# First hop of a graph network: the node rows of the last 848 edges fetched by SyncE instead of GpSimd

## What was changed

SyncE loads the source numbers of the last 848 edges (round 48) into SBUF. At the start of each of its rounds it issues 20 plain transfers, until all 848 are out: it loads 16 numbers at a time into registers, and each transfer copies one row of `f_tab`, at the address in a register, to its place in `g_all`. GpSimd gathers only rounds 0 to 47. VectorE zeroes the last two tiles of `g_all` at the start and waits for all rows before the norm of round 48.

```diff
+LAST = (NI - 1) * ITE
+EDGES_SP = E - LAST
+BATCH = 16
+EACH = 20
...
                 sp.dma_start(dstn[full:NC, 0:E - full * CHUNK], dst[full * CHUNK:E].rearrange("(c e) -> c e", c=1)).then_inc(d_loaded, 16)
+                sp.dma_start(src_r[:, :], src[LAST:E].rearrange("(o e) -> o e", o=1)).then_inc(s_loaded, 16)
+                sp.wait_ge(s_loaded, 16)
+                numbers = [sp.alloc_register(f"source{k}") for k in range(BATCH)]
+                done = 0
+
+                def gather_rows(first, many):
+
+                    for e in range(first, first + many):
+                        if e % BATCH == 0:
+                            sp.load(numbers, src_r[0:1, e:e + BATCH])
+                        row = sp.snap(numbers[e % BATCH], min_val=0, max_val=N - 1)
+                        t, p = LAST // P + e // P, e % P
+                        sp.dma_start(g_all[p:p + 1, t, :], f_tab[bass.ds(row, 1), :]).then_inc(rows_full, 16)
+
                 for i in range(NI + 1):
+                    if done < EDGES_SP:
+                        many = min(EACH, EDGES_SP - done)
+                        gather_rows(done, many)
+                        done += many
                     if i < NI:
                         if i >= 2:
                             sp.wait_ge(acc_done, i - 1)
...
-                for i in range(NI):
+                for i in range(NI - 1):
                     if i >= RING:
                         pool.wait_ge(g_full[i % RING], 16 * T * (i // RING))
                     pool.sem_inc(pool_gate, 1)
...
+                nc.vector.memset(g_all[:, E // P:NTL, :], 0.0)
...
                 def norm(i):
-                    dve.wait_ge(g_full[i % RING], 16 * T * (i // RING + 1))
+                    if i < NI - 1:
+                        dve.wait_ge(g_full[i % RING], 16 * T * (i // RING + 1))
+                    else:
+                        dve.wait_ge(rows_full, 16 * EDGES_SP)
```

More of the change, by code:

```diff
@@ L42 @@
 AHEAD = 3
+LAST = (NI - 1) * ITE
+EDGES_SP = E - LAST
+BATCH = 16
+EACH = 20
+assert EDGES_SP % BATCH == 0
 RING = 4
@@ L108, in gnn_program @@
             need = hsb("need", [1, NT], i32)
-            first_hop(nc, gate, pool_gate, dst, w1l, b1, w1r, w2l, b2, w2r, ones3, w1, b1c, w2g, w2n, b2r, f_tab, a_tab, keep_d, ident, epsc, src_t, need, x_all, g_all, stage_all, ag_all, rc_all)
+            first_hop(nc, gate, pool_gate, src, dst, w1l, b1, w1r, w2l, b2, w2r, ones3, w1, b1c, w2g, w2n, b2r, f_tab, a_tab, keep_d, ident, epsc, src_t, need, x_all, g_all, stage_all, ag_all, rc_all)
             hop_and_nodes(nc, gate, pool_gate, x, f_tab, a_tab, ag_tab, keep_d, out, ident, epsc, ones3, w1, b1c, w2g, w2n, b2r,
@@ L681, in _, with first_hop @@
                         difference(g)
-def first_hop(nc, gate, pool_gate, dst, w1l, b1, w1r, w2l, b2, w2r, ones3, w1, b1c, w2g, w2n, b2r, f_tab, a_tab, keep_d, ident, epsc, src_t, need, x_all, g_all, stage_all, ag_all, rc_all):
+def first_hop(nc, gate, pool_gate, src, dst, w1l, b1, w1r, w2l, b2, w2r, ones3, w1, b1c, w2g, w2n, b2r, f_tab, a_tab, keep_d, ident, epsc, src_t, need, x_all, g_all, stage_all, ag_all, rc_all):
     ctx = ExitStack()
@@ L698, in first_hop @@
         dstn = sb("h1_dst", [NC, CHUNK], i32)
+        src_r = sb("h1_src", [1, EDGES_SP], i32)
         until = sb("h1_until", [NC, NT], i32)
@@ L708, in first_hop @@
         g_full = [sem(f"h1_g_full{k}") for k in range(RING)]
+        s_loaded, rows_full = sem("h1_s_loaded"), sem("h1_rows_full")
         keep_full = [sem(f"h1_keep_full{k}") for k in range(2)]
```

## The program it belongs to

```python
h = jnp.maximum(_layernorm(x, axis=-1), 0.0)
x = x + _L0_gnn_ref(h, edge_attr_16, W_msg, b_msg, W_attn, b_attn, src, dst)
h = jnp.maximum(_layernorm(x, axis=-1), 0.0)
x = x + _L1_gnn_ref(h, edge_index, W1_l, b1, W1_r, W2_l, b2, W2_r)

def _sage_conv(x, edge_index, W_l, b, W_r, num_nodes):
    src, dst = (edge_index[0], edge_index[1])
    msg_sum = jax.ops.segment_sum(x[src], dst, num_segments=num_nodes)
    deg = jax.ops.segment_sum(jnp.ones((edge_index.shape[1],), x.dtype), dst, num_segments=num_nodes)
    agg = msg_sum / jnp.maximum(deg, 1.0)[:, None]
    return agg @ W_l + b + x @ W_r
```

## Where the time went without the edit

| what | value |
|---|---|
| median time, 3 runs | 2861.75 us (2860.95 to 2863.45) |
| the profiled execution's own time | 2857.45 us |
| its span | 2855.7 us |
| GpSimd busy | 2162.5 us (76%) |
| TensorE matmul busy | 1834.3 us (64%) |
| VectorE busy | 1783.8 us (62%) |
| gathers of the first hop (L756), 392 | 380.0 us busy, 119.8 us idle before them |
| gathers of the second hop (L1019), 392 | 369.9 us busy, 133.7 us idle before them |
| SyncE waiting for VectorE's means at L744 | 462.8 us in 49 waits |

### Its profile

The page is one execution under the profiler, slowest core; times in us unless marked ns, Lnnn a source line. Parts: engine busy times, 40 slices in busy tenths (PEclk is TensorE's granted clock), DMA queues, the critical chain, the costliest instruction groups (busy, mean ns, idle before and its releaser), DMA issues. The chain is left out here.

```text
span 2855.7 us, 24132 instructions
## 1 busy us (share of the span) xinstructions
PE 1834.3 (64%) x6020; PEld 1033.8 (36%) x6020; DVE 1783.8 (62%) x2581; ACT 994.3 (35%) x2075; POOL 2162.5 (76%) x2166
## 2 busy tenths in 40 slices
PE   4999999999999999981222222366666534334444
PEld 1554544544544545541111111233333322222222
DVE  6999999999999999984555544322222222222222
ACT  3666666666666666650000000000000001111111
POOL 6788888888888888756777777677777777777772
PEclk9999999999999999999999999856565655555555
DMA  5321111111111111101111121110111012232221
GB/s 182 99 78 43 31 31 31 31 28 26 31 31 31 31 23 30 30 11 17 21 21 20 20 21 20 30 14 14 13 14 13 13 36 76 69 87 72 75 74 47
DMA packets 194027, 113.26 MB, mean 40 GB/s; under 512 B 137893, under 2 KB 171562, under 8 KB 192866
## 3 DMA queue, kind: packets, MB, share of 16 engines
q1 hardware_dynamic: 130078, 91.68, 12.0%
q0 software_dynamic: 62720, 19.79, 6.2%
q10 hardware_dynamic: 1092, 0.24, 0.0%
HBM read 72.02 MB, written 39.52 MB: 39 GB/s over the span
## 5 line engine op out<-in xcount | busy, mean ns | idle before, releaser
L1032 POOL DMA_INDIRECT ag_tab<-ag_all,row_t x392 | 388.5, 991 | 119.5 <-issue 118.9
L1019 POOL DMA_INDIRECT stage_all<-a_tab,g_all x392 | 369.9, 944 | 133.7 <-issue 133.7
L756 POOL DMA_INDIRECT g_all<-f_tab,src_t x392 | 380.0, 969 | 119.8 <-issue 119.8
L395 POOL DMA_INDIRECT f_tab<-f_all,row_t x392 | 391.4, 998 | 93.1 <-issue 71.1
L380 POOL DMA_INDIRECT x_all<-in_x,src_t x384 | 370.6, 965 | 120.0 <-issue 114.5
L526 PE MATMUL p_e<-rows,wts 17*128 17x512 f32 x392 | 403.0, 1129 | 66.8 <-ACT al L456 66.8
L521 PE MATMUL p_hb<-rows,wts 16*128 16x512 f32 x392 | 404.5, 1133 | 1.4 <-ACT rows L440 0.8
L530 PE MATMUL p_wm<-rows,wts 17*128 17x512 f32 x392 | 401.4, 1125 | 2.4 <-DVE e L587 2.4
L540 PEld LDWEIGHTS p_f<-out_sum,ratio 128*128 128x128 f32 x1568 | 341.8, 331 | 153.3 <-issue 153.3
L540 PE MATMUL p_f<-out_sum,ratio 128*128 128x16 f32 x1568 | 352.3, 376 | 8.8 <-ACT f_all L474 7.0
L1169 DVE TENSOR_TENSOR_SCAN h_acc<-h_keep,h_acc,h_two 16x1024 f32<-16x1024 f32 x49 | 114.4, 2334 | 319.6 <-PE h_two L1102 319.6
(11 more groups left out here) (128 smaller groups left out, 3189.6 us busy)
## 6 DMA issues: line engine op xcount, KB each, us to landing
mask_b<-mask_d SPq DMA_DIRECT2D x49, 512.0 KB, 4.1
ag_tab<-zeros SPq DMA_DIRECT2D x8, 1568.0 KB
x_all<-ag_tab SPq DMA_DIRECT2D x23, 512.0 KB, 4.2
f_tab<-none_rows SPq DMA_DIRECT2D x8, 833.0 KB, 8.7
x_all<-in_x,src_t POOLq DMA_INDIRECT x392, 2.4
f_tab<-f_all,row_t POOLq DMA_INDIRECT x392, 2.2
g_all<-f_tab,src_t POOLq DMA_INDIRECT x392, 2.5
stage_all<-a_tab,g_all POOLq DMA_INDIRECT x392, 2.3
```

Source lines behind the costliest of these rows:

```text
L395: pool.indirect_dma_start(f_tab, bass.IndirectOffsetOnAxis(ap=row_t[:, k:k + 1], axis=0), f_all[:, k, :], None) \
L756: pool.indirect_dma_start(g_all[:, k, :], None, f_tab[0:N, :], bass.IndirectOffsetOnAxis(ap=src_t[:, k:k + 1], axis=0)) \
L1019: pool.indirect_dma_start(stage_all[:, k, F:LK], None, a_tab, bass.IndirectOffsetOnAxis(ap=g_all[:, k, F:XW].bitcast(i32), axis=0)) \
L1032: pool.indirect_dma_start(ag_tab, bass.IndirectOffsetOnAxis(ap=row_t[:, k:k + 1], axis=0), ag_all[:, k, :], None) \
```

## On the chip

Change in run time: +1.1%.

The changed kernel takes 2894.23 us (median of 4 runs, 2892.95 to 2897.3), the kernel before 2861.94 us (4 runs, 2860.95 to 2863.45; the first three gave the 2861.75 us above). The ratio is 1.0113, with a 95% interval of 1.0097 to 1.0129: 32.3 us slower.

What follows compares the result with a forecast made beforehand. GpSimd's gathers, 10.2 us a round, set the first hop before; SyncE at 10.9 us becomes the pace. 0.7 x 43 adds 30 us, less 2.2 gained, giving about 2890 us, range 2857 to 3000 us.

Steps and rivals of the forecast that it cites:

- The gain is small, since VectorE's rounds bind as soon as the gathers do not: End of the first hop: eight gathers, 10.2 us, leave GpSimd, but VectorE's sequential rounds let only 2.2 us be gained.
- A row costs SyncE 0.42 us with its address arithmetic: SyncE's rounds: each one-row transfer estimated at 0.42 us including address arithmetic, 8.4 us for the 20 of a round.
- its upper value of 0.43 us: SyncE's row estimate: a one-partition transfer with another right ahead took 0.43 us, the upper of two values around 0.42 us.
- A load of 16 registers costs about 1.3 us: SyncE's rounds: a load taken as twice one register's 0.66 us; with 1.25 loads a round, 1.6 us entered the sum.
- A round of SyncE takes 10.9 us: First hop: rows 8.4, register loads 1.6, keep load and store 0.9 us make 10.9 us against GpSimd's 10.2.
- The lag grows while rows are left: 30 us: First hop: scans wait for SyncE's keep loads, losing 0.7 us in each of 43 rounds, 30 us, never recovered meanwhile.

## Looking back

### Why the prediction was right

The main cause: in the first hop SyncE needs 10.98 us for a round with 20 rows, more than the 10.2 us in which GpSimd gathers in the kernel before, and the scans wait for keep loads that SyncE issues behind those rows. With the same rows but the keep loads issued by ScalarE, the kernel took 0.9984 of the time before; with 18 rows in a round, 0.9986; as changed, 1.0113, which is 32.3 us more.

- **The gain is small, since VectorE's rounds bind as soon as the gathers do not.** The prediction held that of the 10.2 us of eight gathers only 2.2 us lie on the path. With the gathers and the rows both left out, the kernel took 2.0 us less than before (2854.5 against 2856.48 us; the interval of the ratio, 0.9982 to 1.0001, leaves room for none but not for 10.2). Kernels with the rows and without the loss came out further down, 4.5 to 10.9 us under the kernel before, which the prediction did not foresee; the last section has what the traces show of it.
- **A row costs SyncE 0.42 us with its address arithmetic.** Measured: 44 ns of register arithmetic, a move of 29 ns and an issue of 228 ns, with the gaps between them 8.4 us for twenty, 0.42 us each. The prediction had 0.31 us from one small transfer to the next and a tenth for the registers, about what was found; its upper value of 0.43 us was that of a load of node rows into many partitions, which does not bear on a single row.
- **A load of 16 registers costs about 1.3 us.** Measured: 1.226 us in the median of 53. The prediction had doubled the 0.66 us of a load of one register with its waits, which was a guess. With a single load in all, 20 rows a round, the kernel took 0.9957 of the time before, so the loads are enough to decide on which side of GpSimd's round SyncE falls. The Trainium skill, in "Runtime: NRT & Kernel Launch", section "Instruction fetch mechanics", puts a register load (the page speaks of loads from HBM) at about 200 ns for each register. By that 16 would take 3.2 us and a round 10.98 + 1.25 x (3.2 - 1.23) = 13.4 us (an estimate from that page). The trace disagrees for the numbers loaded here from SBUF: 1226 ns for sixteen registers and 270 ns for one (median of 27 in the node stage before), which is 64 ns for each further one.
- **A round of SyncE takes 10.9 us.** Measured: 10.98 us over 42 rounds, against 10.16 us from scan to scan in the kernel before.
- **The lag grows while rows are left: 30 us.** Measured, it grew by 34.3 us between the scans of rounds 0 and 41, which is 0.84 us a round and not 0.7.
- **Two terms were missing or too small, and by luck nearly cancel.** The prediction began with no lag. But the first keep load stood behind the load of the source numbers (8.9 us of waiting) and 20 rows, and the first scan started 10.9 us late, not counting the 3.5 us by which the whole stage began later. And the prediction gave back 2.2 us at the end, where 11.7 us came back: GpSimd was not held up, its gathers were ready, and the last seven rounds ran at VectorE's 8.5 us instead of 10.2. 10.9 + 34.3 - 11.7 is 33.5 us, against 30 - 2.2 = 27.8 predicted and 33.4 us in the first hop; the total of 2894.2 us lies 4 us from the 2890 forecast; either of the two terms alone would have put it some 10 us further off.
- **Contention of the 848 small transfers** was not put among the causes, and the runs bear that out: issued within 454.7 us, more densely than in the changed kernel, they cost nothing once the keep loads were issued by ScalarE.
- **Order.** Putting each keep load ahead of its round's rows left the ratio at 1.0119: it moved the first scan forward, but the last keep load that a scan waits for still stood behind 840 rows. It was now that of the next round, which saved 8.5 us, and each keep load took 0.18 us longer to issue behind a store, 7.6 us in 42 rounds.

### What to carry to other kernels

An engine that only issues transfers has a time budget too: before giving it hundreds of small ones, add up its instructions (issue, address arithmetic, register loads) over a round and hold that against the round of the engine that sets the pace. Here 18 rows fitted and 20 did not. What others wait for should share a queue of instructions with bulk work only if all of it fits into the round; and work taken off the pacing engine is worth only the slack of the next one, about 2 us of 10 here.

### What the runs showed of the hardware

- An issue's cost depends on what was issued right ahead of it: the same keep load took 0.24 us behind single-row transfers and, where only their order was changed, 0.42 us behind a store of 64 KB.
- SyncE issued 848 row transfers within 464 us, one per 0.42 us within a batch, beside GpSimd's gathers, and these took no longer to issue: 953 ns in the mean after and 969 ns before. Their landings did come later, 3.2 us after the issue in the median against 2.5 us before and 2.5 us with no rows, but in the changed kernel nothing waited for them after the first round.
- That gathers were shorter after was unexpected. Before, 39 of the 392 took over 1.0 us, after 12 of 384; each of them ran while VectorE was at work, 25 of the 39 in before beside the counting of destinations (L823, L825), as here:

```profile
1406.67 0.94 POOL L756 DMA_INDIRECT g_all<-f_tab,src_t  x1 [0.30 <-issue]
1407.66 0.68 DVE L823 TENSOR_TENSOR h_under<-h_dst,h_until 98x512 f32<-98x512 int32 x1
1407.91 1.25 POOL L756 DMA_INDIRECT g_all<-f_tab,src_t  x1 [0.30 <-issue]
1408.38 0.69 DVE L825 TENSOR_REDUCE h_counts<-h_under 98x1 f32<-98x512 f32 x1
```

(Timeline of the kernel before.) The 39 add up to 9.6 us over the usual 0.945 us. Where the rounds were held back by SyncE, fewer gathers were long; that the counting fell at other times between the gathers is a guess. That may be why the kernels with 18 rows and with ScalarE's keep loads were 4.5 and 4.9 us under the kernel before, and not 2; it was seen in the traces and not tried by itself. The traces fit it where the gathers set the pace: in the kernels with no rows, with ScalarE's keep loads and with a single register load, 43, 35 and 26 of 384 gathers took over 1.0 us, all gathers sum up to 373.7, 370.3 and 368.6 us, and the first hop took 512.3, 509.0 and 507.3 us. With 18 rows in a round it took 510.3 us, held back by SyncE. Why the number of long gathers differs from kernel to kernel stays open.
